# Batches written out, x read in place, diagonal maxima first, doubled expert weights, and rotation products on Pool

## The chip, the cores and the metric

One core of one Trainium2 chip. The metric is the device time of one execution in microseconds, as a median over runs. The engines are TensorE (PE), VectorE (DVE), ScalarE (ACT), GpSimd (Pool) and SyncE (SP, whose queue issues most transfers).

## The reference

A transformer block on x of 4 batches x 1024 tokens x 128 features: causal attention with 16 heads of 8 features and rotary embedding, a residual with layer norm, then a mixture of 8 experts (top 2, renormalised weights, relu), again a residual with layer norm.

```python
q, k, v = x @ Wq, x @ Wk, x @ Wv            # 16 heads of 8
q, k = rope(q), rope(k)                      # t * cos + rotated(t) * sin
scores = where(causal, q @ k.T / sqrt(8), -inf)
x = layernorm(x + (softmax(scores) @ v) @ Wo)
g = softmax(x @ Wr)
w, idx = top_k(g, 2);  w = w / sum(w)
y = relu(x @ W1[e]) @ W2[e]                  # for each expert e
x = layernorm(x + sum over the two of w * y[idx])
```

## The kernel before

The program of each engine is written from one list of steps, in three sections: `before` (the first batch's preparation and units (0,0) and (0,1)), a hardware loop over b = 0, 1, 2 (`body`), and `tail`. A step is a tuple (kind, batch offset, group, number), and every engine walks the same list and does its own part of each step, in order. So the order of the list is the order on each engine's queue.

Attention runs over 16 units: unit (b, g) is batch b with group g of 4 heads. A unit has 20 score items E (TensorE scores with the causal mask, L847 and L858, ACT's exponential L1019, TensorE's product with v, L775). Between them stand the maximum items M of the next unit (TensorE L820 and L831, VectorE's reduction into `negm` L1098). E, M, projections and small tiles share three PSUM tiles, `slot0` to `slot2`, in turn: TensorE may fill one only when the engine that reads it has emptied it. After the last M item of a half, VectorE joins and splits the maxima into a high and a low part (`split_max`: L1197 only for the second half, then L1200 and L1203 into `mparts`), TensorE transposes them (MT, L836), VectorE copies the rows out (L1107 `mrow`), and SP sends them to the stack (`stq<-mrow`, L675).

One iteration of the loop covers units (b,2), (b,3), (b+1,0), (b+1,1). It begins with step X: Pool copies batch b+1's x to `xnext`, which is the buffer `vraw` (L1345). In unit (b,2) stand the projections of batch b+1: P0 (TensorE transposes `xnext`, L793, and ACT copies it to xT, L1003), P3, P4, P1, P2 (TensorE L802: k, k rotated, q, q rotated; VectorE reads PSUM and multiplies by cos or sin into `tcos` and `tsin`, L1076 and L1078) and P5 (v). `split_step` then adds on Pool (L630), masks to the high part on VectorE (L632) and subtracts on Pool (L635), once for k and once for q. SP stores the parts to DRAM (L653) and loads them back as the operands of the next batch's units (SK, L663 and L665). Unit (b+1,1) ends with the routing of batch b+1: 22 choice steps on VectorE, 16 rank steps K on Pool, 16 scatters S by Pool (`x_rows`, L1369, indirect DMA), and F, in which Pool waits until the scatters have landed.

In the tail, 78 expert tiles T follow (TensorE L925 and L940, ACT L994 and L1039, VectorE's copy `xinT` L1146 and scaling L1158, Pool's indirect store of y, L1390). Per-batch sums Z stand between the later tiles: SP loads two y rows per token (L717), Pool adds x (L1380), VectorE adds (L1168), takes sums and mean (L1171, L1174, L1177), ACT squares (L1043), VectorE sums and takes the variance (L1181, L1184), Pool takes the power (L1383), VectorE multiplies (L1189), SP stores (L746). The last batch's sums stand behind all tiles.

The parts of the code on which the steps below rest:

```python
def steps_of_batch():
    return numbered([("X", 1, 0, 0)] + units_2_3(False) + units_0_1())
...
    return {0: p(0), 1: p(3), 2: p(4), 3: split(1, 0), 5: split(1, 1) + split(1, 2) + p(1), 6: p(2),
            7: [("SQ", 1, 0, 1)] + split(0, 0), 9: split(0, 1) + split(0, 2), 10: p(5),
            11: [("SQ", 1, 0, 0), ("SK", 1, 0, 0)]}
...
                    if kind == "F":
                        pool.wait_ge(scattered, 16 * 2 * NT * (b + 1))
                        pool.sem_inc(x1_free, 1)
```

The keys of the second piece are the E items of unit (b,2) behind which the steps stand; `split(1, i)` is k's, `split(0, i)` q's.

## Time and profile before

| | |
|---|---|
| timed, median of 3 | 902.76 us (901.1 to 909.54) |
| profiled execution | 894.81 us |
| its span | 893.0 us |
| mean granted TensorE clock | 0.901 |

The rows below come from the one profiled execution. Times are us from the span's start, those of a group of instructions end in what ended the idle time ahead of it, in brackets. A window's columns are the span of time, its length, and each engine's busy time with its instructions in parentheses, then the granted TensorE clock as a share of full speed, the share of the DMA engines and GB/s.

### The profile page before, as it was taken

What the parts mean: (1) busy time and instruction counts of PE and PEld (TensorE: products, weight loads), DVE (VectorE), ACT (ScalarE), POOL (GpSimd) and SP (SyncE); (2) the same over time, 40 slices, a digit from 0 to 9 for tenths busy, and PEclk for the clock granted to TensorE, in tenths of its full rate; (3) what the DMA queues carried; (4) which work ended last, traced back from release to release, by engine and by line L of the source; (5) the groups of instructions that cost most, each with busy time, mean ns of one, the idle gap of its engine ahead of it and who ended that gap; (6) DMA issues with size and microseconds to landing.
All of it is one profiled execution on the core that took longest, in us unless ns stands there. A gap on an engine that the chain in (4) does not pass through costs nothing.

```text
span 893.0 us, 20194 instructions
## 1 busy us (share of the span) xinstructions
PE 731.7 (82%) x7222; PEld 450.1 (50%) x7222; DVE 551.7 (62%) x911; ACT 432.3 (48%) x537; POOL 256.9 (29%) x300
## 2 busy tenths in 40 slices
PE   5049989999888389989966999898898989997760
PEld 3024444444454244445433444454445989997760
DVE  4668676778877176875753778768771546224632
ACT  1002664566555146654442566546577556664320
POOL 7200001200304440012063300213500636776451
PEclk9556899999999699998687999979999999999885
DMA  8790000453100126220010442100302212337122
GB/s 259 215 145 2 2 3 1 154 86 68 32 2 18 35 95 143 49 50 1 2 39 13 162 78 70 28 2 11 136 3 61 73 55 76 103 91 208 45 71 71
DMA packets 50889, 61.63 MB, mean 69 GB/s; under 512 B 7569, under 2 KB 36241, under 8 KB 50801
## 3 DMA queue, kind: packets, MB, share of 16 engines
q1 hardware_dynamic: 46256, 50.99, 23.0%
q0 software_dynamic: 4544, 9.38, 3.0%
q8 instruction: 65, 1.06, 0.5%
q14 instruction: 24, 0.19, 0.1%
HBM read 33.77 MB, written 26.05 MB: 67 GB/s over the span
## 4 chain that ended last, share of the span: by engine, by line
PE 54%; issue 11%; POOL 11%; DVE 9%; ACT 6%; SPq 3%; DMA 3%; POOLq 1%; ACTq 0%; DVEq 0%
PE opsum L775 14%; PE slot L847 11%; PE slot L820 8%; DVE negm L1098 5%; ACT probs L1019 5%; POOL x_rows L1369 4%; PE slot L925 4%; POOL y_rows L1390 3%; PE slot L802 3%; PE slot L940 2%; PE opsum L940 2%; PE slot L831 2%; PE slot L864 2%; PE slot L858 2%; SPq L663 1%
## 5 line engine op out<-in xcount | busy, mean ns | idle before, releaser
L1019 ACT ACTIVATE probs<-slot 128x1024 f32<-128x1024 f32 (+1 forms) x320 | 298.0, 938 | 299.2 <-PE slot L858 184.7
L1098 DVE TENSOR_REDUCE negm<-slot 128x2 f32<-128x1024 f32 (+2 forms) x320 | 352.9, 1116 | 134.9 <-PE slot L831 107.8
L775 PE MATMUL opsum<-probs,vaug 128*32 128x256 f32 (+3 forms) x2304 | 185.8, 408 | 3.5 <-ACT probs L1019 3.4
L1390 POOL DMA_INDIRECT y_rows<-xT,xins x78 | 78.3, 1004 | 112.3 <-DVE xT L1158 96.2
L820 PE MATMUL slot<-early,stq 62*128 62x512 f32 (+3 forms) x384 | 79.1, 442 | 30.6 <-issue 24.3
L847 PE MATMUL slot<-stq,early 64*128 64x512 f32 (+3 forms) x384 | 82.8, 457 | 19.6 <-DVE negm L1098 8.7
L925 PE MATMUL slot<-xinT,parts 128*128 128x128 f32 x624 | 86.4, 283 | 6.4 <-DVE xinT L1146 6.2
L820 PE MATMUL slot<-stk,stq 62*128 62x512 f32 (+3 forms) x384 | 76.7, 427 | 12.6 <-DVE negm L1098 6.4
L925 PEld LDWEIGHTS slot<-xinT,parts 128*128 128x128 f32 x624 | 79.1, 199 | 8.3 <-DVE xinT L1146 7.8
L847 PEld LDWEIGHTS slot<-stq,early 64*128 64x128 f32 x384 | 36.0, 198 | 87.6 <-issue 59.6
L847 PE MATMUL slot<-stq,stk 64*128 64x512 f32 (+3 forms) x384 | 77.1, 427 | 1.5 <-DVE negm L1098 0.8
L775 PEld LDWEIGHTS opsum<-probs,vaug 128*32 128x32 f32 x2304 | 50.1, 110 | 55.1 <-issue 37.6
L1039 ACT ACTIVATE parts<-slot 128x512 f32<-128x512 f32 x78 | 46.4, 595 | 46.7 <-PE slot L925 46.7
L847 PEld LDWEIGHTS slot<-stq,stk 64*128 64x128 f32 x384 | 33.9, 187 | 56.4 <-issue 36.7
L820 PEld LDWEIGHTS slot<-early,stq 62*128 62x128 f32 x384 | 37.5, 206 | 45.8 <-issue 26.0
L630 POOL TENSOR_TENSOR wide_rope<-tcos,tsin 128x1024 f32<-128x1024 f32 x6 | 14.2, 2364 | 160.2 <-DVE tsin L1078 145.0
L831 PE MATMUL slot<-maskb,pickb 64*128 64x128 bf16 (+2 forms) x768 | 59.6, 236 | 0.0
L940 PE MATMUL slot<-w2s,parts 128*128 x312 | 44.7, 289 | 12.2 <-ACT parts L1039 12.2
L994 ACT ACTIVATE parts<-w1s 128x512 f32 x78 | 49.1, 629 | 9.7 <-issue 3.6
L820 PEld LDWEIGHTS slot<-stk,stq 62*128 62x128 f32 x384 | 36.3, 200 | 30.5 <-issue 15.8
L858 PE MATMUL slot<-pickb,maskb 64*128 64x64 bf16 (+1 forms) x768 | 49.7, 209 | 0.0
L509 POOL TENSOR_TENSOR rest<-rest,stat 128x1024 f32<-128x1024 f32 x3 | 5.7, 1896 | 147.9 <-DVE stat L505 147.9
(176 smaller groups left out, 803.8 us busy)
## 6 DMA issues: line engine op xcount, KB each, us to landing
k_dram<-parts SPq DMA_DIRECT2D x16, 512.0 KB, 5.2
stq<-q_dram SPq DMA_DIRECT2D x128, 64.0 KB, 3.5
xins<-x_rows SPq DMA_DIRECT2D x78, 65.0 KB, 1.9
q_dram<-parts SPq DMA_DIRECT2D x8, 512.0 KB, 4.5
early<-k_dram SPq DMA_DIRECT2D x16, 256.0 KB, 4.6
stk<-k_dram SPq DMA_DIRECT2D x16, 256.0 KB, 3.9
yk<-y_rows SPq DMA_DIRECT2D x8, 512.0 KB, 4.7
w1s<-in_L_ffn_W_dram SPq DMA_DIRECT2D x1, 2048.0 KB, 9.0
```

Source lines behind the costliest of these rows:

```text
L775: mm = nc.tensor.matmul(opsum[half][32 * h:32 * h + 32, 512 - w + first:512 - w + last], vaug[g][:, j, h, :], probs[k % RING][:, bank, col ...
L820: mm = nc.tensor.matmul(ps[:, bank, col:col + keys], stq[g][rows, half, j, P * (i % 4):P * (i % 4) + P].bitcast(F32R), stk[g][rows, j, 512 ...
L831: mm = nc.tensor.matmul(on[:, :, keys - P + after:keys], pickb[rows, k, :], maskb[rows, k, after:].unsqueeze(1).to_broadcast([TILE_ROWS, p ...
L847: mm = nc.tensor.matmul(ps[:, bank, col:col + w], stk[g][rows, h // 2, P * j:P * j + P].bitcast(F32R), stq[g][rows, half, h // 2, 512 - w: ...
L858: mm = nc.tensor.matmul(on[:, :, queries], maskb[rows, k, :], pickb[rows, k, queries].unsqueeze(1).to_broadcast([TILE_ROWS, pairs, TILE_RO ...
L925: mm = nc.tensor.matmul(hid_ps[k % 2][:, P * c:P * c + P], w1e[k % SB][:, P * c:P * c + P], xinT[k % SB][:, :], start=True, stop=True, ski ...
L940: mm = nc.tensor.matmul(y_ps[k % 2], hid[k % SB][:, P * c:P * c + P], w2s[:, bass.ds(e, 1), c, :], start=(c == 0), stop=(c == FC - 1))
L994: nc.scalar.activation(w1e[k % SB], w1s[:, bass.ds(e, 1), :].rearrange("p e f -> p (e f)"), ACT.Copy).then_inc(w1_there, 1)
L1019: nc.scalar.activation(probs[m % RING][:, :, 0:wide], slot[s][:, :, 0:wide], ACT.Exp, scale=SCALE).then_inc(left[s], 1)
L1039: nc.scalar.activation(hid[(m - 2) % SB], hid_ps[m % 2], ACT.Relu).then_inc(hid_out, 1)
L1098: nc.vector.tensor_reduce(dst, src, AX.X, ALU.max, negate=True).then_inc(left[s], 1)
L1390: nc.gpsimd.indirect_dma_start(y_rows, bass.IndirectOffsetOnAxis(ap=xin[k % XB][:, D:D + 1].bitcast(U32), axis=0), y[k % YB], None).then_i ...
```

## The change

- The loop over batches is written out: constants in place of register waits, and no semaphore increments for them (`settled`).
- Step X is gone. TensorE transposes batch b+1's x from `xall`, where it lies since the start.
- The maximum items of the second half begin with the diagonal ones (up to 128 to 512 keys), then the eight full ones; the transpose of the first half's maxima stands behind the second of them as before. `late=2` in place of 4 spreads the next batch's first maxima over more of unit (b,3).
- In the body, ACT copies P1 to P4 from PSUM to `tcos` and `tsin` (L1004 after), and Pool multiplies them in place by cos and sin (L1329 after) ahead of its add (L625 after). VectorE's four products per batch are gone (but for the first batch, in `before`). P1's copy waits for Pool's k add, since it overwrites `tcos`.
- The variance step of the first layer norm moves from Pool to VectorE in the body.
- The expert weights are doubled and the scaling of y adds x (`scalar_tensor_tensor`): the two rows of a token then sum to twice the residual sum, and the norm that follows uses 4 EPS. Pool's add of x leaves the sums, whose steps are renumbered and placed anew; the last batch's sums go in two halves.

```diff
@@ max_items
-    for i in range(8):
-        for part, keys in enumerate([512, P * (i - 3)] if i >= 4 else [P * (i + 1)]):
+    spans = [(i, 0, P * (i + 1)) for i in range(4)] + [(i, 1, P * (i - 3)) for i in range(4, 8)]
+    spans += [(i, 0, 512) for i in range(4, 8)]
...
+    for i, part, keys in spans:
@@
+NORM_ON_DVE = (0, 1, 3, 4)
@@ units_2_3
-                0: [("SK", 1, 1, 0)], 6: laid(0), 7: laid(1), 8: laid(2), 10: [("SK", 1, 2, 0)]}), late=4))
+                0: [("SK", 1, 1, 0)], 6: laid(0), 7: laid(1), 8: laid(2), 10: [("SK", 1, 2, 0)]}), late=2))
@@ steps_of_batch
-    return numbered([("X", 1, 0, 0)] + units_2_3(False) + units_0_1())
+    return numbered(units_2_3(False) + units_0_1())
@@ steps_of_tail
-    end += [("Z", 0, 3, m) for m in range(12)]
+    halves = [("Z", half, 3, 0) for half in range(2)] + [("Z", half, 3, m) for half in range(2) for m in range(1, 6)]
+    end += halves + [("Z", half, 3, m) for half in range(2) for m in range(6, 11)]
@@ sections
-            with eng.Fori(0, B - 1) as b:
+            for b in range(B - 1):
                 do(b, body)
@@ choose
-                ins = v.tensor_tensor(x1[m - 20][:, :, D + 1], rs[:, m - 20, :], rs[:, 3, :], ALU.mult)
+                ins = v.scalar_tensor_tensor(x1[m - 20][:, :, D + 1], rs[:, m - 20, :], 2.0, rs[:, 3, :], ALU.mult, ALU.mult)
@@ tensor
-                        src = xall[:, t, :] if steps is before else xnext[:, t, :]
-                        if steps is not before and t == 0:
-                            pe.wait_ge(xnext_done, b + 1)
-                        mm = nc.tensor.transpose(at(t), src, ident[:, :])
+                        if b + db == 1 and t == 0:
+                            pe.wait_ge(x_rest_in, 16)
+                        mm = nc.tensor.transpose(at(t), xall[:, NT * (b + db) + t, :], ident[:, :])
@@ scalar
+                    if kind == "P" and 1 <= m < 5 and steps is not before:
+                        if m in (1, 3):
+                            act.wait_ge(split_chain, SPLIT_STEPS * (2 * (b + db) + (0 if m == 1 else -1)) + 1)
+                        act.wait_ge(filled[s], used + 1)
+                        nc.scalar.activation((tsin, tcos)[m % 2][:, :], flat, ACT.Copy).then_inc(left[s], 1)
@@ vector
-                    if kind == "P" and 1 <= m < 5:
+                    if kind == "P" and 1 <= m < 5 and steps is before:
@@ scale_y
-                nc.vector.tensor_scalar(y[k % YB], y_ps[k % 2], xin[k % XB][:, D + 1:D + 2], None, ALU.mult
-                                        ).then_inc(y_out, 1)
+                nc.vector.scalar_tensor_tensor(y[k % YB], y_ps[k % 2], xin[k % XB][:, D + 1:D + 2], xin[k % XB][:, 0:D],
+                                               ALU.mult, ALU.add).then_inc(y_out, 1)
@@ gpsimd
-                            taken(pool, b, steps, "P", 1, 0, 2 * g + 2)
+                            for at, (t, angle) in enumerate(((tcos, cosT), (tsin, sinT))):
+                                taken(pool, b, steps, "P", 1, 0, 2 * g + 1 + at)
+                                nc.gpsimd.tensor_tensor(t[:, :], t[:, :], angle[:, :], ALU.mult).then_inc(turned, 1)
+                            pool.wait_ge(turned, 4 * b + 4 - 2 * g)
...
-                        nc.gpsimd.tensor_copy(xnext[:, :, :], xall[:, tokens(b + 1), :]).then_inc(xnext_done, 1)
...
-                    if kind == "Z" and m == 1:
-                        pool.wait_ge(yk_in[g], 32)
-                        pool.wait_ge(x1_kept, g + 1)
-                        nc.gpsimd.tensor_tensor(yk[g][:, 0], yk[g][:, 0], xall[:, tokens(g), :], ALU.add).then_inc(summed, 1)
```

Where the instructions stand on three engines. Pool, from the start of an iteration through the two rotations, before (the scatters, the wait for their landing and the branch stand ahead of it, at the iteration's end):

```order
L1345 ISA [waits vaug_done]
L1345 COPY vraw<-xall 128x1024
L469 ISA
L1337 REGISTER_ALU [waits left2]
L628 ISA [waits parts_out]
L630 TENSOR_TENSOR wide_rope<-tcos,tsin 128x1024 [waits split_chain]
L628 REGISTER_ALU
L635 TENSOR_TENSOR parts<-wide_rope,parts 128x1024 [waits split_chain]
```

The same place in the changed program, at the start of the second batch's body (`left2` and so on say that ACT has emptied that slot):

```order
L1355 DMA x_rows0<-x1,xr 26496x130
L1355 DMA x_rows0<-wide_rope,xr 26496x130
L1329 TENSOR_TENSOR tcos<-tcos,cosT 128x1024 [waits scattered,left2]
L1329 TENSOR_TENSOR tsin<-tsin,sinT 128x1024 [waits left2]
L625 TENSOR_TENSOR wide_rope<-tcos,tsin 128x1024 [waits split_chain,parts_out,turned]
L630 TENSOR_TENSOR parts<-wide_rope,parts 128x1024 [waits split_chain]
L1329 TENSOR_TENSOR tcos<-tcos,cosT 128x1024 [waits left0]
L1329 TENSOR_TENSOR tsin<-tsin,sinT 128x1024 [waits left1]
L625 TENSOR_TENSOR wide_rope<-tcos,tsin 128x1024 [waits split_chain,parts_out,turned]
L630 TENSOR_TENSOR parts<-wide_rope,parts 128x1024 [waits split_chain]
```

The copy of x has left, the wait `scattered` stands on the first product, and four products stand among the adds and subtractions. ACT in unit (b,2) around E5 and E6, before (exponentials, and registers of the loop):

```order
L1019 ACTIVATE probs1<-slot1 128x2x256 [waits filled1]
L1016 REGISTER_ALU
L1017 REGISTER_ALU [waits pv_done]
L1019 ACTIVATE probs2<-slot1 128x1024 [waits filled1]
L1017 REGISTER_ALU [waits pv_done]
L1019 ACTIVATE probs3<-slot0 128x1024 [waits filled0]
```

And in the changed program, where `tcos<-slot0` is P1's copy and `tsin<-slot1` P2's:

```order
L1020 ACTIVATE probs1<-slot2 128x2x256 [waits filled2,pv_done]
L1004 ACTIVATE tcos<-slot0 128x1024 [waits filled0,split_chain]
L1020 ACTIVATE probs2<-slot0 128x1024 [waits filled0,pv_done]
L1004 ACTIVATE tsin<-slot1 128x1024 [waits filled1]
L1020 ACTIVATE probs3<-slot1 128x1024 [waits filled1,pv_done]
L1020 ACTIVATE probs0<-slot0 128x1024 [waits filled0,pv_done]
```

P1's copy, with its wait for Pool's add, now stands ahead of E6's exponential and all later ones. VectorE in unit (b,2) from the mask of k on, before:

```order
L632 TENSOR_SCALAR parts<-wide_rope 128x1024 [waits split_chain]
L1071 REGISTER_ALU
L1076 TENSOR_TENSOR tcos<-slot0,cosT 128x1024 [waits split_chain,filled0]
L1098 TENSOR_REDUCE negm<-slot1 128x2 [waits filled1]
L1200 TENSOR_SCALAR mparts<-negm 128x2x8 [waits left1]
L1202 ISA
L1203 TENSOR_TENSOR mparts<-negm,mparts 128x2x8 [waits max_chain]
```

And in the changed program:

```order
L627 TENSOR_SCALAR parts<-wide_rope 128x1024 [waits split_chain]
L1099 TENSOR_REDUCE negm<-slot1 128x2 [waits filled1]
L1201 TENSOR_SCALAR mparts<-negm 128x2x8 [waits left1]
L1204 TENSOR_TENSOR mparts<-negm,mparts 128x2x8 [waits max_chain]
L1099 TENSOR_REDUCE negm<-slot2 128x4 [waits filled2] x2
L1108 COPY mrow<-slot0 32x128 [waits mrow_in0,filled0]
```

The product between mask and reduction has left, and the maxima split stands where Pool subtracts and multiplies.

## Rows read from the trace of the kernel before

**Rows 1.** The page of the kernel before, its first part.

```profile
PE 731.7 (82%) x7222; PEld 450.1 (50%) x7222; DVE 551.7 (62%) x911; ACT 432.3 (48%) x537; POOL 256.9 (29%) x300
```

**Rows 2.** Windows around the boundary into the second iteration.

```profile
294.70:306.00 11.30, 0.01 (x2) 0.03 (x1) 0.07 (x1) 1.02 (x1) 7.10 (x8) 0.50 0.12 41
...
306.00:309.30 3.30, 3.30 (x18) 2.54 (x18) 0.24 (x1) 1.02 (x1) 0.00 (x0) 0.50 0.00 0
...
309.30:312.00 2.70, 2.70 (x18) 1.24 (x16) 1.31 (x2) 1.02 (x1) 0.00 (x0) 0.99 0.02 6
...
288.00:349.00 61.00, 43.33 (x418) 22.54 (x418) 30.61 (x39) 22.07 (x26) 22.45 (x19) 0.86 0.31 89
```

**Rows 3.** Timeline of VectorE, the ends of the units (b,1).

```profile
139.50 0.17 DVE L1197 TENSOR_TENSOR negm<-negm 128x16 f32<-128x16 f32 x1
...
287.82 0.17 DVE L1197 TENSOR_TENSOR negm<-negm 128x16 f32<-128x16 f32 x1
...
458.29 0.17 DVE L1197 TENSOR_TENSOR negm<-negm 128x16 f32<-128x16 f32 x1
```

**Rows 4.** Timeline of Pool, first rotation adds, and the copy of x.

```profile
151.73 2.37 POOL L630 TENSOR_TENSOR wide_rope<-tcos,tsin 128x1024 f32<-128x1024 f32 x1 [123.51 <-DVE tsin L1078]
...
304.82 1.03 POOL L1345 COPY vraw<-xall 128x1024 f32 x1 [2.23 <-DMA x_rows<-wide_rope,xr]
...
316.46 2.37 POOL L630 TENSOR_TENSOR wide_rope<-tcos,tsin 128x1024 f32<-128x1024 f32 x1 [10.61 <-DVE tsin L1078]
...
486.77 2.36 POOL L630 TENSOR_TENSOR wide_rope<-tcos,tsin 128x1024 f32<-128x1024 f32 x1 [10.84 <-DVE tsin L1078]
```

**Rows 5.** Chain of waits, the last scatter's landing at that boundary.

```profile
301.64 2.35 DMA x_rows<-wide_rope,xr
```

**Rows 6.** Timeline of TensorE, units (b,2), (b,3) and the later boundary.

```profile
154.64 1.98 PE L802 MATMUL slot<-xT,wq 128*128 128x512 f32 x4
...
185.05 0.44 PE L847 MATMUL slot<-stq,stk 64*128 64x384 f32 x2
...
187.32 0.42 PE L820 MATMUL slot<-early,stq 62*128 62x128 f32 x4
...
476.07 1.94 PE L793 MATMUL slot<-ident,vraw 128*128 128x128 f32 x8 [11.04 <-POOL vraw L1345]
```

**Rows 7.** Timeline of TensorE, late expert tiles.

```profile
816.08 1.16 PE L925 MATMUL slot<-xinT,parts 128*128 128x128 f32 x8 [2.23 <-DVE xinT L1146]
...
831.08 1.67 PE L925 MATMUL slot<-xinT,parts 128*128 128x128 f32 x8 [2.79 <-DVE xinT L1146]
```

**Rows 8.** Timeline of ACT, then VectorE, unit (0,2).

```profile
143.67 1.02 ACT L1003 ACTIVATE xT<-slot 128x1024 f32<-128x1024 f32 x1
...
146.93 1.23 DVE L1076 TENSOR_TENSOR tcos<-slot,cosT 128x1024 f32<-128x1024 f32 x1 [1.42 <-PE slot L802]
...
154.29 0.68 DVE L632 TENSOR_SCALAR parts<-wide_rope 128x1024 uint32<-128x1024 uint32 x1
...
159.26 0.18 DVE L1203 TENSOR_TENSOR mparts<-negm,mparts 128x16 f32<-128x16 f32 x1
```

**Rows 9.** Timeline of VectorE, late expert tiles.

```profile
814.60 1.22 DVE L1168 TENSOR_TENSOR yk<-yk 128x1024 f32<-128x1024 f32 x1 [2.37 <-POOL yk L1380]
...
827.84 3.00 DVE L1184 TENSOR_SCALAR vraw<-vraw 128x8 f32<-128x8 f32 x1
...
850.76 1.23 DVE L1189 TENSOR_TENSOR yk<-yk,vraw 128x1024 f32<-128x1024 f32 x1 [1.58 <-POOL vraw L1383]
```

**Rows 10.** Timeline of Pool, late expert tiles and the end.

```profile
828.45 2.35 POOL L1380 TENSOR_TENSOR yk<-yk,xall 128x1024 f32<-128x1024 f32 x1
...
877.47 2.33 POOL L1380 TENSOR_TENSOR yk<-yk,xall 128x1024 f32<-128x1024 f32 x1 [7.99 <-DMA yk<-y_rows]
...
886.40 1.67 POOL L1383 TENSOR_TENSOR vraw<-vraw,neg_half 128x8 f32<-128x8 f32 x1 [6.60 <-DVE vraw L1184]
```

**Rows 11.** Timeline of SP's queue, the last store.

```profile
889.36 0.38 SPq L746 DMA_DIRECT2D out_dram<-yk  x1
```

More of the change, by code:

```diff
@@ L53, in max_items @@
 def max_items():
+    spans = [(i, 0, P * (i + 1)) for i in range(4)] + [(i, 1, P * (i - 3)) for i in range(4, 8)]
+    spans += [(i, 0, 512) for i in range(4, 8)]
     out = []
-    for i in range(8):
-        for part, keys in enumerate([512, P * (i - 3)] if i >= 4 else [P * (i + 1)]):
-            whole = keys <= 256
-            out += [(i // 4, i, part, keys, heads) for heads in ([(0, 1, 2, 3)] if whole else [(0, 1), (2, 3)])]
+    for i, part, keys in spans:
+        whole = keys <= 256
+        out += [(i // 4, i, part, keys, heads) for heads in ([(0, 1, 2, 3)] if whole else [(0, 1), (2, 3)])]
     return out
@@ L437, in build @@
         y_stored = [sem(f"y_stored{i}") for i in range(YB)]
-        yk_in = [sem(f"yk_in{b}") for b in range(B)]
-        summed = sem("summed")
+        yk_in = [sem(f"yk_in{b}") for b in range(B + 1)]
         mixed = sem("mixed")
@@ L459, in slot_of @@
         def slot_of(b, n):
-            if isinstance(b, int) and b < 0:
+            if b < 0:
                 return n % SLOTS, n // SLOTS
@@ L624, in split_step @@
         def split_step(eng, ops, bb, which, m):
-            if m or not which or not isinstance(bb, int):
+            if m or not which or bb:
                 eng.wait_ge(split_chain, SPLIT_STEPS * (2 * bb + 1 - which) + m)
@@ L708, in load_tile, with load_sums @@
                 sp.dma_start(xin[k % XB], x_rows[i][bass.ds(row, P), :]).then_inc(tile_in[k % XB], 16)
-            def load_sums(b):
-                tiles = ALL_TILES if b == B - 1 else GROUP_TILES[0]
-                for i in range(YB):
-                    sp.wait_ge(y_stored[i], 16 * len(range(i, tiles, YB)))
+            def load_sums(i, half):
+                tiles = ALL_TILES if i == B - 1 else GROUP_TILES[0]
+                for k in range(YB):
+                    sp.wait_ge(y_stored[k], 16 * len(range(k, tiles, YB)))
+                now = part_of(i, half)
                 for k in range(2):
-                    at = (k * T + b * NT) * P
-                    sp.dma_start(yk[b][:, k], y_rows[at:at + NT * P].rearrange("(t p) d -> p t d", p=P)
-                                 ).then_inc(yk_in[b], 16)
+                    at = (k * T + i * NT) * P
+                    sp.dma_start(yk[i][:, k, now], y_rows[at + P * now.start:at + P * now.stop].rearrange("(t p) d -> p t d", p=P)
+                                 ).then_inc(yk_in[i + half], 16)
             def section(b, steps):
@@ L1163, in sum_up @@
                 v = nc.vector
-                total = yk[i][:, 1]
-                if m == 2:
-                    dve.wait_ge(summed, i + 1)
-                    v.tensor_tensor(total, total, yk[i][:, 0], ALU.add).then_inc(mixed, 1)
+                now, n = part_of(i, half), i + half
+                total, square = yk[i][:, 1, now], yk[i][:, 0, now]
+                if m == 1:
+                    dve.wait_ge(yk_in[n], 32)
+                    v.tensor_tensor(total, total, square, ALU.add).then_inc(mixed, 1)
+                elif m == 2:
+                    dve.wait_ge(mixed, 4 * n + 1)
+                    v.tensor_reduce(stats[:, i, 0, now], total, AX.X, ALU.add).then_inc(mixed, 1)
@@ L1352, in section @@
                         lay_v(g)
[L1353 to L1354 removed]
+                    if kind == "L" and steps is body and m not in NORM_ON_DVE:
+                        layer_norm(pool, nc.gpsimd, b, m)
                     if kind == "LS":
[L1356 removed]
+                        norm_squares(pool, b, res, sq)
                     if kind == "LP":
[L1358 removed]
+                        norm_power(pool, b)
                     if kind == "K" and steps is body:
[L1360 removed]
+                        rank(pool, nc.gpsimd, b, m)
                     if kind == "S":
```

127 lines of the change are left out of this document (48 added, 79 removed).

## The prediction

> **What bounds the kernel now.** I read the page's sums first: TensorE is busy 82% of the span, VectorE 62%, Pool only 29% [rows 1]. So time is to be had only where TensorE stands, and an engine at 29% can still be the one waited for in a stretch. The measured median is 902.76 us (901.1 to 909.54); the profiled execution took 894.81, of which 893.0 are the span. The sum below is made against the profiled execution and then set on the median; about 1% (9 us) is what a measurement of this kernel can tell from no change.
>
> The windows then show where TensorE stands: in the 61 us from 288 it is busy 43.33, and inside them lie 11.3 us with nothing at all [rows 2]. That is the boundary of a batch. VectorE ends unit (b,1) at 139.50, 287.82 and 458.29 [rows 3]; Pool's first rotation add for the next batch starts at 151.73, 316.46 and 486.77 [rows 4]. It is the same list of steps each time, but the distances are 12.23, 28.64 and 28.48 us: the second and third entries lose 16.41 and 16.25 us. What is lost is in one chain: the last of 16 scatters of routed rows is issued at 301.64 and lands 2.35 later [rows 5], then Pool copies x at 304.82 [rows 4], then TensorE transposes the copy, after 11.04 us idle in the later boundary, and at 1.94 us for its eight tiles [rows 6]. The granted clock is 0.50 from 294.7 to 309.3 and 0.99 behind it [rows 2], that is 1.2 against 2.4 GHz: half speed outlasts the stand by 3.3 us and so costs another 1.65.
>
> The last 55 us of the tiles and the end are the other place. VectorE's and Pool's steps of the per-batch sums stand between the experts' tiles there, and TensorE has gaps of 2.23 and 2.79 behind VectorE's copy of the next tile [rows 7].
>
> **The change, part by part.** *x read in place.* The copy leaves, and with it TensorE's wait on the scatters. Both boundaries go: -16.41 - 16.25 = **-32.7**. The first entry had no such wait and gives nothing. Register waits, which leave with the loop, get nothing: the first entry and the prologue's units run at the pace of the later ones.
>
> *What inherits the wait.* Pool's queue still holds the scatters and their landing. In the changed order the instruction behind them is Pool's cosine product, then the sine product, the add. Pool comes free at 301.64 + 2.35 = 303.99 [rows 5]. No row shows a product on Pool; the nearest is its add of the same shape, 2.37 us [rows 4]. So the add ends at 303.99 + 3 x 2.37 + two handovers of 0.1 = 311.3, which is 23.5 after the unit's end at 287.82. TensorE's P1 (the first projection that ACT must not copy before that add) is filled at 154.64 + 1.98 = 156.62 [rows 6] in the first batch, 17.1 after the unit's end at 139.50. So ACT stands at P1's copy for 23.5 - 17.1 = 6.4 us, with the exponentials of E6 and on queued behind it, and VectorE's mask step (0.68 at 154.29 [rows 8]) waits for the same add with the maximum reductions behind it. With both readers of PSUM held, three slots are soon full and TensorE stands about as long. Two boundaries: **+12.8**. Half clock behind a stand, 1.65 each: **+3.3**. In the first batch the add ends near 156, before P1 is there: no stand. Bounds: 0, if the slots bridge it, to 9 per boundary.
>
> *Four products per batch go from VectorE (1.23 each) to Pool, four ACT copies come.* ACT copies such a tile in 1.02 [rows 8], 0.2 less than VectorE held the slot. VectorE's 4.9 us per batch lie mostly beside TensorE's work; I take **-1** in all, between 0 and one product per batch, -3.7.
>
> *The shared work of Pool and VectorE.* The mask ends 0.7 us after the k add; Pool's subtraction then runs from there for 2.4, and its q products, add and mask wait follow back to back. In that stretch VectorE takes the small maxima split (L1200, then L1203, 0.18 at 159.26 [rows 8]) with no Pool operation beside it today. What such a meeting does is seen once: at 827.84 a VectorE operation on 8 columns took 3.00 us and ended when Pool's add at 828.45 (2.35 long) did [rows 9, 10]. So I let L1200 wait for the end of the subtraction and L1203 for that of the first product: 3.7 us on VectorE, of which the slots cover about 1.4. **2.3 x 3 = +6.9**, bounds 0 and 8.4 each. The Trainium skill, "SBUF — State Buffer", section "Who interferes with whom", says that a VectorE instruction with two SBUF inputs, or in a two-port mode, excludes a Pool one, and that whoever issues first holds the pair for the whole instruction. The row at 827.84 agrees for the second sort; none here shows L1203's sort held. If only the second sort were held, L1200's 1.4 would go under the slots' 1.4, and the forecast would be 6.9 less, 876.
>
> *Order of the maxima, and `late` 2 for 4.* The same 22 items, so no work is added; the transpose of the maxima moves an item ahead and SP sends it before the k and q parts. SP's stores of k then stand behind the transpose, which is done while Pool still subtracts: 0. The first maximum of the next batch needs the reloaded stack and stood at 187.32 with no wait; it is now asked for before E2 at about 185.05 [rows 6]. At most 2.3 per batch; I take **0**, because nothing was waited for at 187.32 and q's parts shift little (three Pool operations against VectorE's two in the same stretch).
>
> *Sums between the tiles.* Doubled weights let the scaling add x, so Pool's four adds of 2.35 go. The first gap, 2.23, stood behind VectorE's add at 814.60, itself waiting 2.37 for Pool's [rows 7, 9]; the second, 2.79, stood behind the operation of 3.00; at 850.76 VectorE waited 1.58 for Pool's power with tile work behind it [rows 9], which moves further from its producer. I take 2.2 + 2.8 + 1.2 = **-6.2** (bounds 0 and -9). The scaling keeps its VectorE instruction.
>
> *The end.* The chain is Pool's add at 877.47, VectorE's five operations of 1.23, ACT's square, Pool's power at 886.40 (1.67) [rows 10], and the store at 889.36 [rows 11]: 11.9 us. Without Pool's add and in two halves, VectorE does ten operations of 0.62 and four of 0.17 (as its other tiny ones, [rows 3]). Ahead of the first half's power stand seven and three of them, 7 x 0.62 + 3 x 0.17 = 4.9, near 5.3 with the handovers; two powers of 1.67 in a row end near 8.6, and the last half product 0.6 later: 9.3. With smaller loads and stores **-3.0** (bounds -1 and -5).
>
> **Sum:** -32.7 + 12.8 + 3.3 - 1 + 6.9 + 0 - 6.2 - 3.0 = -19.9. That makes 874.9 for the profiled execution and 902.76 - 19.9 = **883** for the median.
>
> **Rivals.** *Slower: Pool's train holds VectorE to its end.* Subtraction, two products and an add follow each other with no gap. If a waiting VectorE operation doesn't get in between two Pool ones, L1200 is held not for 1.4 us but until the add's end, 8.4 instead of 2.3, three times: +18.3, and each such stand drops the clock, 3 x 1.65 = +5. 883 + 23.3 = 906, slower than before. The point that decides it: whether the VectorE operation gets its turn at the first boundary between two Pool operations. For it: at 827.84 the operation sat through a Pool scatter's end and the add too. Against: that is one row, and the Pool operations now have waits between them. If the stack's reload then comes late too (2.3 x 3 and more), it passes 912.
>
> *More gain: no stand at P1.* Pool's path to the scatters is a chain of 20 tiny rank steps. If the written-out program shortens its pauses, so that the scatters land sooner, and the slots bridge the rest, the 16.1 of the inherited wait vanish: 883 - 16.1 = 867, and 860 if the port costs nothing either. Against it: the rank steps wait for each other, not for registers, and the scatters keep their pitch.
>
> *The end gives nothing.* In the tiles, ACT's part and VectorE's remaining sums may fill the gaps again, and halves cost twice the fixed part: 9.2 lost, 892, within 1.2% of before.
>
> *The change doesn't do what it says.* If the boundary's length is set by Pool's add and all behind it, not by x, then the add moves only from 316.46 + 2.37 to 311.3, 7.5 us per boundary, in place of 16.4 - 8.05 = 8.3: 1.6 in all, so this rival is inside the forecast.
>
> **Chances.** Forecast 0.55 (872 to 893), more gain 0.17 (860 to 871), the end gives nothing 0.10 (892 to 895), the port 0.18 (899 to 915). The range 861 to 905 leaves out about half of the port's case and a little below, 0.15 to 0.2 in all. Faster by over 1% (under 893.7): most of the first, all of the second, half of the third, 0.72. Slower by over 1% (over 911.8): the upper end of the port's case, 0.08. Within 1%: 0.20.
>
> **What the profile would show.** Right: transposes of batches 2 and 3 with no Pool releaser ahead of them and no 11 us gap; Pool's products starting right when the last scatter lands; TensorE standing 5 to 8 us some 17 us after the unit's end at the second and third boundaries and not at the first, released by ACT's copy of P1 or VectorE's mask; L1201 or L1204 stretched to 1 to 4 us beside Pool; no gap behind the sums' first add. Wrong: a stretched VectorE operation of over 6 us per batch (the port), no stand at the boundaries (more gain), or a wait for the reloaded stack at the first maximum of the next batch.

## The result, and the profile after

The changed kernel takes 854.11 us (median of 4, 852.19 to 861.39) against 901.93 for the kernel before (median of 4, 900.09 to 909.54), a ratio of 0.947 with a 95% interval of 0.940 to 0.953. On a second chip it was 854.0 against 898.83, ratio 0.950 (0.945 to 0.956). A ratio is taken over the executions within 1.5% of their kernel's fastest, while a median counts all. So it gained 45 to 48 us where 20 were forecast, and the time lies 7 us under the range.

The two profiled executions differ by less: 894.81 to 861.39, spans 893.0 to 859.6, 33.4 us. The one of before was faster than all four timed runs of before, that of after the slowest of after. In them, attention (to the last exponential's end) ends at 660.67 in place of 681.58, 20.9 sooner where the forecast's terms make 10.7; the rest takes 199.0 in place of 211.4, 12.5 less where they make 9.2.

The boundary. Timeline of VectorE after, the ends of the units (b,1) (they answer to [rows 3]), and of Pool, the first rotation adds and what stands ahead (they answer to [rows 4]):

```profile
136.81 0.17 DVE L1198 TENSOR_TENSOR negm<-negm 128x16 f32<-128x16 f32 x1
...
286.83 0.18 DVE L1198 TENSOR_TENSOR negm<-negm 128x16 f32<-128x16 f32 x1
...
445.35 0.17 DVE L1198 TENSOR_TENSOR negm<-negm 128x16 f32<-128x16 f32 x1
```

```profile
150.83 2.36 POOL L625 TENSOR_TENSOR wide_rope<-tcos,tsin 128x1024 f32<-128x1024 f32 x1
...
300.91 2.35 POOL L1329 TENSOR_TENSOR tcos<-tcos,cosT 128x1024 f32<-128x1024 f32 x1 [1.51 <-DVE negm L1099]
303.22 2.37 POOL L1329 TENSOR_TENSOR tsin<-tsin,sinT 128x1024 f32<-128x1024 f32 x1
305.67 2.34 POOL L625 TENSOR_TENSOR wide_rope<-tcos,tsin 128x1024 f32<-128x1024 f32 x1
308.81 2.35 POOL L630 TENSOR_TENSOR parts<-wide_rope,parts 128x1024 f32<-128x1024 f32 x1 [0.81 <-DVE parts L627]
311.11 2.35 POOL L1329 TENSOR_TENSOR tcos<-tcos,cosT 128x1024 f32<-128x1024 f32 x1
...
463.90 2.34 POOL L625 TENSOR_TENSOR wide_rope<-tcos,tsin 128x1024 f32<-128x1024 f32 x1
```

From the unit's end to the add's start it is 14.0, 18.8 and 18.6 us, where it was 12.2, 28.6 and 28.5: the boundary's loss falls from 16.3 to 4.7, and the first batch pays 1.8 for two products on Pool. The row at 300.91 names a reduction as releaser; VectorE had ended it at 300.85, but the scatters' landing is what the wait stands on (at 459.15 the same product follows the landing of `x_rows`).

The stand. ACT holds P1's copy for Pool's add, then TensorE finds no free slot and stands, that is idles (timelines of ACT and of TensorE after):

```profile
308.04 1.02 ACT L1004 ACTIVATE tcos<-slot 128x1024 f32<-128x1024 f32 x1 [5.60 <-POOL wide_rope L625]
```

```profile
301.67 1.98 PE L798 MATMUL slot<-xT,wq 128*128 128x512 f32 x4
...
304.55 0.96 PE L772 MATMUL opsum<-probs,vaug 128*32 128x192 f32 x16
309.12 0.50 PE L843 MATMUL slot<-stq,stk 64*128 64x512 f32 x2 [3.61 <-ACT tcos L1004]
309.92 3.58 PE L798 MATMUL slot<-xT,wqr 128*128 128x512 f32 x4 [0.30 <-DVE negm L1099]
```

The second boundary has 5.39 and 3.39 there. ACT's idle time begins before P1 is there: TensorE has filled it at 301.67 + 1.98 = 303.65, so its copy is held for 4.4 us (4.2 at the second boundary). TensorE has other work until 305.51 and stands for 3.6. The matmuls behind the stand take 3.58 in place of some 1.98 [rows 6]: half clock, 1.6 lost.

The split of the maxima beside Pool (timeline of VectorE after, second batch; it answers to 159.26 in [rows 8]):

```profile
309.90 1.29 DVE L1201 TENSOR_SCALAR mparts<-negm 128x16 uint32<-128x16 uint32 x1
311.23 2.27 DVE L1204 TENSOR_TENSOR mparts<-negm,mparts 128x16 f32<-128x16 f32 x1
```

L1201 ends at 311.19, right behind the subtraction (308.81 + 2.35), L1204 at 313.50, right behind the first product (311.11 + 2.35). In the first batch they take 0.91 and 2.27, in the third 1.29 and 2.27, and TensorE stands 1.49, 0.66 and 0.45 behind them.

The late tiles and the end, as windows of after: from 131 us behind the last exponential to the last scatter, then to the end.

```profile
791.67:840.50 48.83, 37.72 (x287) 35.71 (x285) 27.23 (x54) 20.68 (x34) 28.51 (x22) 0.93 0.39 117
...
840.50:859.64 19.14, 0.00 (x0) 0.00 (x0) 7.39 (x14) 1.26 (x2) 3.00 (x3) 0.55 0.29 86
```

The same windows of before:

```profile
812.58:868.53 55.95, 40.09 (x273) 38.12 (x271) 29.55 (x53) 19.35 (x32) 32.50 (x25) 0.85 0.29 86
...
868.53:892.99 24.46, 0.00 (x0) 0.00 (x0) 6.46 (x7) 1.06 (x1) 4.96 (x3) 0.51 0.30 89
```

The late tiles take 7.1 less, the end 5.3.

### The profile page after: what moved, and what is told of

The parts are those of the page before. It is cut to its first block, busy times and chain, and to the rows that moved or that the text cites. A ratio compares the mean times of both kernels' runs of the same rounds, so it can differ in the third digit from the quotient of the medians.

```text
span 859.6 us, 18863 instructions
## 1 busy us (share of the span) xinstructions
PE 736.0 (86%) x7222; PEld 450.9 (52%) x7222; DVE 545.5 (63%) x909; ACT 444.2 (52%) x550; POOL 275.3 (32%) x303
## 4 chain that ended last, share of the span: by engine, by line
PE 53%; DVE 12%; POOL 11%; ACT 7%; issue 6%; DMA 5%; SPq 5%; ACTq 1%; POOLq 0%; DVEq 0%
PE opsum L772 14%; PE slot L843 11%; PE slot L816 8%; DVE negm L1099 7%; ACT probs L1020 5%; PE slot L921 4%; POOL x_rows L1355 3%; POOL y_rows L1372 3%; PE opsum L936 3%; PE slot L936 3%; SPq L658 2%; PE slot L860 2%; PE slot L827 2%; PE slot L854 2%; DMA q_dram<-parts 1%
## 5 line engine op out<-in xcount | busy, mean ns | idle before, releaser
L1372 POOL DMA_INDIRECT y_rows<-xT,xins x78 | 82.4, 1056 | 111.8 <-DVE xT L1159 99.3
L843 PE MATMUL slot<-stq,early 64*128 64x512 f32 (+3 forms) x384 | 83.0, 457 | 15.1 <-DMA stq<-mrow 7.4
L816 PE MATMUL slot<-stk,stq 62*128 62x512 f32 (+3 forms) x384 | 78.6, 437 | 5.8 <-DVE negm L1099 4.8
L1329 POOL TENSOR_TENSOR tcos<-tcos,cosT 128x1024 f32<-128x1024 f32 x6 | 14.1, 2349 | 122.1 <-ACT tcos L1004 119.0
L816 PEld LDWEIGHTS slot<-stk,stq 62*128 62x128 f32 x384 | 37.5, 205 | 28.1 <-DVE negm L1099 12.4
L936 PE MATMUL slot<-w2s,parts 128*128 x312 | 42.1, 278 | 10.9 <-ACT parts L1040 10.1
```

What stands on the lines that cost most here:

```text
L816: mm = nc.tensor.matmul(ps[:, bank, col:col + keys], stq[g][rows, half, j, P * (i % 4):P * (i % 4) + P].bitcast(F32R), stk[g][rows, j, 512 ...
L843: mm = nc.tensor.matmul(ps[:, bank, col:col + w], stk[g][rows, h // 2, P * j:P * j + P].bitcast(F32R), stq[g][rows, half, h // 2, 512 - w: ...
L936: mm = nc.tensor.matmul(y_ps[k % 2], hid[k % SB][:, P * c:P * c + P], w2s[:, bass.ds(e, 1), c, :], start=(c == 0), stop=(c == FC - 1))
L1372: nc.gpsimd.indirect_dma_start(y_rows, bass.IndirectOffsetOnAxis(ap=xin[k % XB][:, D:D + 1].bitcast(U32), axis=0), y[k % YB], None).then_i ...
```

## The experiments

Each is compared with the kernel before on its own chip. All keep the whole computation.

| kernel | median us | ratio to before (95%) |
|---|---|---|
| e0_after, changed kernel again | 854.0 | 0.9504 (0.9449 to 0.9559) |
| l1_unrolled | 903.85 | 0.9976 (0.9924 to 1.0028) |
| l2_unrolled_x | 872.44 | 0.9699 (0.9650 to 0.9748) |
| u1_rot_dve | 841.74 | 0.9363 (0.9314 to 0.9411) |
| u1_old_max | 845.95 | 0.9378 (0.9345 to 0.9412) |
| u1_late4 | 831.82 | 0.9247 (0.9203 to 0.9290) |
| u1_old_both | 847.09 | 0.9428 (0.9362 to 0.9494) |
| v1_k_on_dve | 844.15 | 0.9390 (0.9353 to 0.9428) |
| a_late4 | 850.1 | 0.9393 (0.9343 to 0.9443) |
| l2_new_max | 862.64 | 0.9566 (0.9517 to 0.9616) |
| u1l4_whole | 838.59 | 0.9280 (0.9241 to 0.9319) |
| u1l4_pool_busy | 844.01 | 0.9320 (0.9266 to 0.9375) |
| l2_same_chip | 871.59 | 0.9686 (0.9658 to 0.9714) |
| l2_sums | 849.19 | 0.9410 (0.9368 to 0.9452) |
| l2_norm | 869.27 | 0.9684 (0.9650 to 0.9718) |

**The spread of the changed kernel (e0_after).** No edit.

> The changed kernel unaltered, for its spread. Theory 1 (the forecast's terms are right against one profiled execution, but executions differ in how long the clock is at half, and the profiled one of before was its fastest, that of after its slowest): times between 850 and 862 us, mean clock 0.91 to 0.93, longer where the clock is lower; the kernel before on the same chip between 895 and 910; ratio 0.94 to 0.95. Theory 2 (the profiled executions are typical and the extra 14 us come from something the profile shows): every execution within 3 us of 861 and the ratio near 0.96.

Four executions took 852.85 to 858.35 with mean clocks of 0.921 to 0.929, 14 of the kernel before 893.62 to 911.42 with 0.878 to 0.907. Theory 1 holds: one program's time moves by 10 us and more, with its clock. Where that comes from shows in the same place of two executions. Windows of after, around the start of unit (3,1):

```profile
558.80:565.80 7.00, 6.33 (x79) 4.12 (x75) 4.26 (x8) 4.46 (x6) 1.07 (x2) 1.00 0.00 0
565.80:586.20 20.40, 20.34 (x157) 11.37 (x151) 11.38 (x31) 6.17 (x9) 0.00 (x0) 0.50 0.01 3
```

And of the second execution:

```profile
555.90:562.90 7.00, 6.32 (x82) 4.18 (x80) 4.27 (x8) 4.18 (x5) 0.71 (x1) 1.00 0.01 2
562.90:573.20 10.30, 10.24 (x73) 5.38 (x65) 5.32 (x15) 3.53 (x5) 0.00 (x0) 0.50 0.01 2
```

TensorE idled 0.7 of the 7 us ahead in both; the clock (last column but two) is then 0.50 for 20.4 us in the one and for 10.3 in the other: 5 us between them in one place.

**The loop written out alone (l1_unrolled).**

```diff
-            with eng.Fori(0, B - 1) as b:
+            for b in range(B - 1):
```

(and `b == B - 1` where the code asked whether b is a constant)

> The kernel before with its loop over batches written out and nothing else. Theory 1 (register waits cost nothing): 0.995 to 1.005 of before, the copy of x still 17 us behind the boundary. Rival (register waits and the jump back slow every item of 15 units a little): 5 to 15 us less, 0.983 to 0.994, with the idle time of TensorE inside units shorter.

0.9976 with 1 inside the interval: theory 1, though the interval leaves room for 7 us. The `settled` increments, which the changed kernel drops together with the loop, still stand in this kernel and in l2_unrolled_x, l2_new_max, l2_same_chip and l2_norm.

**x in place as well (l2_unrolled_x).** The edit above, and

```diff
-    return numbered([("X", 1, 0, 0)] + units_2_3(False) + units_0_1())
+    return numbered(units_2_3(False) + units_0_1())
...
-                        src = xall[:, t, :] if steps is before else xnext[:, t, :]
+                        mm = nc.tensor.transpose(at(t), xall[:, NT * (b + db) + t, :], ident[:, :])
```

> The kernel before with the loop written out and x read in place; rotations, maxima and sums as before. By the forecast's working: 32.7 us go; Pool's k add still stands behind the scatters and can end at 306.4 at the first boundary, 18.6 behind the unit's end where VectorE's product of P1 wants it at 17.1, so some 1.5 and a short half clock come back at each: 26 to 30 us less than before, 0.967 to 0.971. Rival (what is behind the scatters sets the pace however x is read): 10 to 16 us less, 0.982 to 0.989.

0.9699 is 27 us, inside what was expected. The wait behind the scatters is there, but small: TensorE's longest behind VectorE's product is 3.0.

**The rotations back on VectorE (u1_rot_dve).** The changed kernel without ACT's copies and Pool's products:

```diff
-                    if kind == "P" and 1 <= m < 5 and steps is before:
+                    if kind == "P" and 1 <= m < 5:
...
-                            for at, (t, angle) in enumerate(((tcos, cosT), (tsin, sinT))):
-                                taken(pool, b, steps, "P", 1, 0, 2 * g + 1 + at)
-                                nc.gpsimd.tensor_tensor(t[:, :], t[:, :], angle[:, :], ALU.mult).then_inc(turned, 1)
+                            taken(pool, b, steps, "P", 1, 0, 2 * g + 2)
```

> The changed kernel with the four rotation products of each batch back on VectorE out of PSUM, no copies by ACT, everything else as changed. Theory 1 (the products behind the scatters on Pool, and the port, cost more than they relieve VectorE of): stands of 3.6 and 3.4 us at P1 fall to under 2, the maxima split takes 0.17 each again; 6 to 12 us less than the changed kernel, 842 to 848. Rival (the relief of VectorE is what gave the unforeseen part of the gain): 5 to 15 us more than the changed kernel, 859 to 869.

841.74, 12.3 less than the changed kernel beside it, at the foot of theory 1's range: moving the rotations to Pool costs time. The stands at P1 are gone (TensorE's longest wait behind VectorE's product is 0.5), and the split takes 0.17 to 0.22. In its trace the next batch's first maximum now waits for the stack (TensorE's timeline):

```profile
184.43 0.44 PE L816 MATMUL slot<-early,stq 62*128 62x128 f32 x4 [2.60 <-DMA early<-k_dram]
```

**k's products on VectorE, q's on Pool (v1_k_on_dve).** ACT copies `1 <= m < 3` alone, VectorE multiplies `m >= 3`.

> The changed kernel with k's two products back on VectorE and q's two left on Pool behind ACT's copies. It takes the two products from between the scatters and the k add, and leaves two Pool products beside VectorE's split of the maxima. Theory 1 (the stand at P1 is what the products cost, and the held split costs about 1 per batch): 843 to 848. Rival (the held split and q's way over Pool cost as much as the stand): 849 to 854.

844.15, theory 1: without two products between scatters and k add, 9.9 of the 12.3 us come back (a difference of 0.0027 against u1_rot_dve, inside the intervals). L1201 and L1204 still take up to 1.75 and 2.27.

**late=4 again (u1_late4, a_late4).**

```diff
-                0: [("SK", 1, 1, 0)], 6: laid(0), 7: laid(1), 8: laid(2), 10: [("SK", 1, 2, 0)]}), late=2))
+                0: [("SK", 1, 1, 0)], 6: laid(0), 7: laid(1), 8: laid(2), 10: [("SK", 1, 2, 0)]}), late=4))
```

> The variant with the rotations on VectorE, and late=4 as before in place of 2. Theory 1 (the next batch's first maximum waits for the reloaded stack, 2.6 and 2.1 us in the two traced batches, because it is asked for two items sooner): 2 to 6 us less than the variant, 836 to 840. Rival (the wait only moves, since the maxima left are then denser and VectorE is late): 841 to 845.

831.82, 9.9 less and more than theory 1 allowed. The variant's waits of TensorE in attention have this group, which is gone here:

```profile
PE slot L816 <- DMA early<-k_dram: 7.0, 3, 2.6
```

This is the best kernel of the study, 0.9247 of before.

> The changed kernel (854.0 on one chip, 854.11 on another) with late=4 as before in place of 2. Theory 1 (in the changed kernel the stand at P1 delays TensorE as much as the stack, so the first maximum waits only 1.4 and 0.3 us there): 849 to 853. Rival (asking for the first maximum two items later is worth as much as in the variant with rotations on VectorE, 10 us): 842 to 846.

850.1 is 3.9 less than the changed kernel's 854.0, theory 1's range, but these are the medians of two chips. The ratios, each against the kernel before on its own chip, differ by 0.0111, the rival's 10 us, with intervals that just don't overlap. So `late=4` gains here too, more likely by the rival's size; how much is not settled.

**The order of the maxima (u1_old_max, u1_old_both, l2_new_max).**

```diff
-    spans = [(i, 0, P * (i + 1)) for i in range(4)] + [(i, 1, P * (i - 3)) for i in range(4, 8)]
-    spans += [(i, 0, 512) for i in range(4, 8)]
+    for i in range(8):
+        for part, keys in enumerate([512, P * (i - 3)] if i >= 4 else [P * (i + 1)]):
```

The first two put the old order into u1_rot_dve, with late=2 and with late=4; the third puts the new order into l2_unrolled_x, with late=4.

> The variant with the rotations back on VectorE (measured 841.74 against the changed kernel's 854.0), and in it the old order of the maxima as well. Theory 1 (the order of the maxima, priced at nothing in the forecast, carries part of the unforeseen gain: in the prologue's units 3 us, and more in the units (b,1) where the clock falls): 847 to 856. Rival (the order is neutral, and the rest of the gain is the sums between the tiles): 840 to 844.

> The variant with the rotations on VectorE, the old order of the maxima and late=4: what is left of the change is the loop written out, x in place, one tiny step of the first norm on VectorE and the new sums. Theory 1 (the new sums, priced at 9.2, are worth 14 to 18 since the tail of the kernel before is longer in most executions than in the profiled one, and the order of the maxima the rest): 853 to 859. Rival (the sums give 9 as forecast): 861 to 865.

> The kernel before with the loop written out and x in place (0.9699 of before), and the new order of the maxima with late=4; rotations and sums as before. Theory 1 (the order is worth what it was in the variant, 0.9247 against 0.9428, by itself): 0.950 to 0.957 of before. Rival (its worth there was mostly in the executions' half-clock stretches, and hangs on the rest): 0.962 to 0.970.

With late=4 the new order is worth 0.0181 (0.9428 to 0.9247) in the one kernel and 0.0133 (0.9699 to 0.9566) in the other, 12 to 16 us: theory 1 of the third run. With late=2 it is worth 0.0015, which cannot be told from nothing; u1_old_max, 845.95, falls between its two ranges. The demand for the stack two items sooner doesn't explain that alone, since u1_old_max has it too and no wait for the stack. The stack itself comes later in the new order. SP's queue in the first batch, u1_old_max:

```profile
157.68 4.31 SPq L647 DMA_DIRECT2D k_dram<-parts  x4
...
176.41 0.42 SPq L659 DMA_DIRECT2D early<-k_dram  x1
```

And u1_rot_dve, which differs from it by the order alone and runs some 3 us ahead:

```profile
160.88 1.26 SPq L670 DMA_DIRECT2D stq<-mrow  x2
162.19 4.34 SPq L648 DMA_DIRECT2D k_dram<-parts  x4
...
177.45 0.42 SPq L660 DMA_DIRECT2D early<-k_dram  x1
```

In the old order k's stores begin when Pool's subtraction ends (157.66). In the new one the subtraction ends at 154.63 and the stores stand behind the maxima's rows until 162.19. The reload starts 36.2 and 40.2 us after the last exponential of unit (0,1): 4 us later, which `late=4` covers and `late=2` does not.

u1_old_both is faster than its theory 1, so what it still has of the change must be worth more (below). Waits of TensorE in attention, u1_old_both (total, times, longest):

```profile
PE slot L815 <- DVE negm L1092: 10.2, 22, 0.9
PE slot L842 <- DVE negm L1092: 9.7, 13, 1.3
```

And u1_late4, which differs from it by the order alone:

```profile
PE slot L816 <- DVE negm L1093: 8.0, 21, 0.8
PE slot L843 <- DVE negm L1093: 4.7, 8, 0.9
```

The same reductions are waited for 12.7 us in place of 19.9. In these two traces the clock differs too; windows of all attention, first u1_old_both, then u1_late4:

```profile
67.80:645.20 577.40, 530.85 (x5721) 267.75 (x5721) 421.79 (x614) 328.12 (x369) 118.29 (x147) 0.96 0.21 51
```

```profile
67.70:632.58 564.88, 522.44 (x5706) 264.17 (x5705) 420.61 (x614) 327.65 (x369) 118.28 (x147) 0.98 0.21 52
```

TensorE has 4.1 us less idle and is busy 8.4 less with the same matmuls (some are missing from the records), at a mean clock of 0.98 for 0.96. That the order brings the 8.4 is not shown by one execution of each, as two executions of the changed kernel differ by 12.9 there (546.3 and 533.5); the 12 to 16 us stand on the ratios.

**The sums and the norm step (l2_same_chip, l2_sums, l2_norm).** l2_sums is u1_old_both with `NORM_ON_DVE = (0, 1, 3)`, which is l2_unrolled_x with the new sums and without the `settled` increments; l2_norm is l2_unrolled_x with `m in (0, 1, 3, 4)` on VectorE.

> The kernel before with the loop written out and x in place, once more as the base of the next two: 870 to 874, 0.967 to 0.971 of before.

> The base with the new sums alone (weights doubled, scaling adds x, steps placed anew, last batch in halves). Theory 1 (the sums alone carry it: 5 at the end, 7 from TensorE's waits between the tiles, and 4 to 7 from half-clock stretches behind these waits): 16 to 20 us less than the base, 853 to 857, with a tail of 196 to 200 us against 212 to 216. Rival (half of the 24 lies elsewhere): 860 to 865 with a tail of over 203.

> The base with the variance step of the first norm on VectorE, nothing else. Theory 1 (a 128x8 operation of 0.2 us moves nothing): within 2 us of the base. Rival (it frees Pool in front of the rank steps, and the stand behind the scatters gets shorter): 5 to 8 us less than the base, with Pool's scatters that much sooner behind the unit.

The norm step is nothing (0.9684 against 0.9686). l2_sums gains 0.0276 or 22 to 25 us, more than theory 1 said. Waits of TensorE in the tail, l2_same_chip:

```profile
PE slot L939 <- ACT parts L1038: 12.5, 6, 3.1
PE slot L924 <- DVE xinT L1145: 7.9, 3, 4.0
```

And l2_sums:

```profile
PE slot L935 <- ACT parts L1033: 9.6, 5, 2.9
PE opsum L935 <- ACT parts L1033: 3.0, 1, 3.0
```

The 7.9 us behind VectorE's copy of the next tile are gone, those behind ACT stay (12.5, 12.6). Their late tiles and ends, l2_same_chip and then l2_sums:

```profile
789.57:850.77 61.20, 42.29 (x278) 40.23 (x276) 31.07 (x54) 19.65 (x33) 34.44 (x25) 0.83 0.32 93
850.77:874.67 23.90, 0.00 (x0) 0.00 (x0) 6.46 (x7) 1.06 (x1) 4.96 (x3) 0.53 0.27 78
```

```profile
788.79:835.73 46.94, 36.84 (x272) 35.26 (x271) 26.55 (x53) 19.46 (x32) 27.49 (x20) 0.89 0.38 113
835.73:854.49 18.76, 0.00 (x0) 0.00 (x0) 7.40 (x14) 1.26 (x2) 3.00 (x3) 0.57 0.30 87
```

14.3 and 5.1 us, 19.4 together. Of the 14.3, 8.8 are idle time of TensorE and 5.5 busy time (5.0 if all tiles are counted, as this window holds 278 matmuls in the one and 272 in the other), as its clock rises from 0.83 to 0.89. The profiled execution of before had only 55.95 in that stretch; four of the five traces with the old sums and the loop written out have 58.9 to 61.2, the fifth 57.13.

What the `settled` increments give shows ahead of the tail. Pool's last step ahead of the scatters, and its k add behind their landing, at the first boundary, l2_same_chip and then l2_sums, in which the unit ends at 287.68 and 287.78:

```profile
280.50 0.20 POOL L621 CAST xr<-row_f 128x16 uint32<-128x16 f32 x1 [0.17 <-POOL row_f L552]
...
303.55 2.36 POOL L630 TENSOR_TENSOR wide_rope<-tcos,tsin 128x1024 f32<-128x1024 f32 x1 [1.59 <-DMA x_rows<-wide_rope,xr]
```

```profile
278.57 0.20 POOL L615 CAST xr<-row_f 128x16 uint32<-128x16 f32 x1
...
301.24 2.37 POOL L624 TENSOR_TENSOR wide_rope<-tcos,tsin 128x1024 f32<-128x1024 f32 x1 [1.59 <-DMA x_rows<-wide_rope,xr]
```

And TensorE behind that add, in the same order:

```profile
307.83 0.49 PE L846 MATMUL slot<-stq,stk 64*128 64x512 f32 x2 [1.66 <-DVE tcos L1075]
308.96 3.42 PE L801 MATMUL slot<-xT,wqr 128*128 128x512 f32 x4 [0.64 <-DVE negm L1097]
```

```profile
305.99 0.50 PE L842 MATMUL slot<-stq,stk 64*128 64x512 f32 x2
306.77 1.98 PE L797 MATMUL slot<-xT,wqr 128*128 128x512 f32 x4 [0.28 <-DVE negm L1092]
```

Without the increments the pauses of 0.17 to 0.18 between the rank steps are under 0.1, the k add starts 13.5 us behind the unit in place of 15.9, and TensorE's wait of 1.66 with the half clock behind it does not come. From P1's start to the transposes of the output `osb` TensorE takes 16.1 and 12.6 us: 3.5 at this boundary. So the 22 to 25 us are not the sums alone. What the increments give in the tail, where one stood ahead of each of the 78 stores of y, was not run by itself.

**The last batch in one piece (u1l4_whole).**

```diff
-    end += halves + [("Z", half, 3, m) for half in range(2) for m in range(6, 11)]
+    end += [("Z", 0, 3, m) for m in range(11)]
```

(and the slice of tiles and the count of stores to match)

> The best so far (rotations on VectorE, late=4, 831.8) with the last batch's sums in one piece, not in halves. The end from the last scatter on is 24.5 us before and 19.1 to 19.3 in all kernels with the new sums. Theory 1 (2.4 of these 5.3 are Pool's add, the halves give 2 to 3.5): the end 21.3 to 22.8, the time 834 to 836. Rival (the halves give nothing, since fixed parts double): the end 19 to 20, the time within 1 us of 831.8.

The end takes 21.71 against 19.28: the halves are worth 2.4 of the 5.2 to 5.3, Pool's add the other. The time, 838.59, is 6.8 over the best, more than that; by the ratio it is 0.0033, 3 us, with intervals that overlap.

**Pool kept busy beside the split (u1l4_pool_busy).** Into the best kernel, behind k's subtraction:

```diff
+                        if m == 2 and g == 1:
+                            for k in range(2):
+                                nc.gpsimd.tensor_tensor(vraw[:, :, :].rearrange("p a c -> p (a c)"), cosT[:, :], sinT[:, :], ALU.add).then_inc(junked, 1)
+                                pool.wait_ge(junked, 2 * b + k + 1)
```

> The best so far (831.8) with two added Pool additions of 128x1024 from SBUF, whose result nobody uses, right behind k's subtraction in each of the three batches; P5's copy waits for them, later than they end. Theory 1 (Pool's reads shut out VectorE's split of the maxima, whichever engine does the rotation): L1201 and L1204 in these three places take 1 to 2.4 us in place of 0.17, TensorE stands 1 to 1.5 behind them, 3 to 5 us more in all, 835 to 837. Rival (the long L1204 of the changed kernel came from the ACT copies or from its own wait): 0.17 each, 831 to 833.

VectorE's timeline in the second batch, and Pool's:

```profile
307.14 0.18 DVE L1197 TENSOR_SCALAR mparts<-negm 128x16 uint32<-128x16 uint32 x1
307.35 2.27 DVE L1200 TENSOR_TENSOR mparts<-negm,mparts 128x16 f32<-128x16 f32 x1
```

```profile
307.24 4.80 POOL L1329 TENSOR_TENSOR vraw<-cosT,sinT 128x1024 f32<-128x1024 f32 x2
```

0.17 in the best kernel, 2.27 here, ended with the first of the two additions; TensorE stands 1.14 behind it in the second and third batch each. In the first batch the step that falls beside Pool is L1197 (0.72), and L1200 slips in between the two additions. So it is a Pool operation beside it that holds the split, not ACT's copies: theory 1 in the mechanism. The time (0.9320 against 0.9247, intervals overlapping) is more than 3 to 5 us. The trace has 37.5 us at half clock in the units (b,1), the best kernel's 10.2, far from the edit; whether the edit brings them is not shown.

## Why the prediction was wrong

**Right.** *The boundary.* 16.4 and 16.25 us were to go; from the last exponential of unit (b,1) to the second of the next unit, after stands 16.7 and 16.4 better than before. *What inherits the wait.* Named with place and engine: Pool's products behind the scatters, ACT at P1's copy, TensorE behind full slots, not at the first entry. *The shared work of Pool and VectorE.* L1201 held to the subtraction's end and L1204 to the first product's, 3.2 to 3.6 us on VectorE where 3.7 were worked out; but the slots bridged more of it, and TensorE stood 2.6 in all for the 6.9 of the sum. The rule of the Trainium skill ("SBUF — State Buffer", "Who interferes with whom") that the forecast cited, that two SBUF inputs exclude a Pool operation that reads SBUF, had no row then; 2.27 for 0.17, with and without Pool beside it, agrees. The decisive point of the slower rival is answered too: in all three batches, and between the two additions of u1l4_pool_busy, the waiting VectorE operation got in at the first boundary between two arithmetic operations of Pool. The row at 827.84, where one sat through the end of a scatter and an add, stays as it is: no run here tells a scatter from an add.

**Mis-sized downwards: the cost of the rotations.** Between the second and twelfth exponential of the three units (b,2), the profiled execution loses 0.6, 6.3 and 8.1 us against before, 15.1 in all, where 12.8 + 3.3 + 6.9 = 23.0 stood. P1's copy is held 4.4 and 4.2 us and not 6.4, because the scatters land 2 us sooner behind the unit's end; TensorE stands 3.6 and 3.4, as it has work left for most of another us. The scatters land sooner because Pool's rank steps follow each other with pauses of under 0.1 where it was 0.18. That is a part of the rival "no stand at P1"; it comes from the `settled` increments, not from the loop, since l1_unrolled still has 0.18. The whole move costs 12.3 us by u1_rot_dve.

**The step that failed: "Sums between the tiles", and with it "The end".** Forecast 6.2 + 3.0; in l2_sums late tiles and end are 14.3 + 5.1 = 19.4 us shorter than in its base. The waits behind VectorE were read rightly (6.2 in the trace of before, 7.9 in the base), and they went. Missing were the half clock that stands behind most of the late tiles' gaps (5.0 us of busy time), which the forecast charged behind the two stands of the boundary and nowhere else; 2 us at the end; and that the profiled execution of before, by which the terms were sized, has a shorter tail than the traces with the loop written out. No other execution of before was traced. Which part of the new sums does it, Pool's add that is gone or the steps' new places, was not run by itself; the halves give 2.4 (u1l4_whole).

The whole gain of l2_sums is 22 to 25. What lies beyond the 19.4 fits a term that the forecast does not have: it gave nothing for register waits, which l1_unrolled bears out, and did not price the `settled` increments that leave with them. They are worth 3.5 us at the one boundary where two traces can be laid side by side. The whole attention of these traces is equal (591.1 and 590.1 us), but the one of l2_sums is the slowest of its six executions.

**The second: "Order of the maxima, and `late`", taken as 0.** "The same 22 items, so no work is added" was true, but order decides whether VectorE's reduction is ready when TensorE wants the slot. The new order is worth 12 to 16 us with late=4. "SP's stores of k then stand behind the transpose, which is done while Pool still subtracts: 0" was wrong: they begin 7.6 us after the subtraction in u1_rot_dve, and the reload with them is 4 us late. So late=2 takes some 10 us back; 7.0 of them are the wait for the stack in u1_rot_dve, which the forecast named, priced at 0 to 2.3 per batch and set among its signs of being wrong. In the changed kernel it is 1.8 and 4.1 in two executions. Together order and `late` make 0.9428 to 0.9363, 6 us, with intervals that overlap.

Summed by ratios, in us of the 899 of the first chip: x in place with the loop -27, sums and `settled` -24, order and `late` -6, rotations +13, which is the measured 0.9504. These are steps of one chain of runs (l2_unrolled_x, u1_old_both, u1_rot_dve, the changed kernel), so they must add up; that l2_sums has 0.0276 on another chip, where the chain has 0.0271, is the check. The forecast's terms in that division are about -27 (its -32.7 with what then still stands behind the scatters, by the expectation of l2_unrolled_x), -9, 0 and +16.

## What to carry to other kernels

Where a program's clock falls often, remove a gap and it may give back more than its length: look at the granted clock behind every gap that goes, not only the longest, and at several executions before a term is sized on one. An order of steps with the same work is not free of price: ask of each reader of PSUM whether it is done when the slot is wanted. And a change of many parts that wins can contain one that loses: undoing the move to Pool and `late=2` took the kernel from 0.950 to 0.925 of before.

## What the runs showed that was not expected

The granted clock falls to 0.50 (1.2 GHz) at the start of unit (b,1) although TensorE idled only 0.7 us of the 7 ahead, and stays there for 3.4, 10.3 or 20.4 us in executions of the same program. Both executions shown have such a fall in all three units (b,1), the best kernel has shorter and later ones; ahead of it TensorE runs the unit's transposes and the router's small products. In attention the mean clock is 0.92 before, 0.93 and 0.96 in two executions of the changed kernel, and 0.98 in the best. What chooses the length was not found.
